# Where VectorE takes the reciprocal in an attention head loop

### Which function is being tuned?

```python
def _attn(xq, xc, Wq, Wk, Wv, Wo, bo):
    q = (xq @ Wq).reshape(B, N, HEADS, D_HEAD)
    k = (xc @ Wk).reshape(B, S, HEADS, D_HEAD)
    v = (xc @ Wv).reshape(B, S, HEADS, D_HEAD)
    scores = jnp.einsum('bnhd,bshd->bhns', q, k) * scale
    attn = jax.nn.softmax(scores, axis=-1)
    out = jnp.einsum('bhns,bshd->bnhd', attn, v).reshape(B, N, HEADS * D_HEAD)
    return out @ Wo + bo
x = _attn(_ln(x, g1, b1), _ln(x, g1, b1), Wq1, Wk1, Wv1, Wo1, bo1) + x
x = _attn(_ln(x, g2, b2), context, Wq2, Wk2, Wv2, Wo2, bo2) + x
x = _geglu_ff(_ln(x, g3, b3), Wp, bp, Wf, bf) + x
```

### Which lines change?

In the head loop of VectorE the reciprocal of head h is written in front of the maximum of head h+2 instead of behind it. Nothing else is changed.

```diff
             rmsnorm(1)
             maximum(1)
             for h in range(NH2):
+                inverse(h)
                 if h + 2 < NH2:
                     maximum(h + 2)
-                inverse(h)
                 if h >= 1:
                     probs_out(h - 1)
                 if h == 1:
```

### What did one profiled run look like?

How to read it: one execution, slowest core, us unless ns; L and a number is a source line. 1 busy time by engine, 2 the same in 40 slices (tenths; PEclk the granted TensorE clock), 3 DMA queues, 4 the chain that set the end, 5 groups by cost and what they waited for, 6 DMA issues and landing times. The chain is left out here.

```text
span 414.8 us, 5308 instructions; the slowest of 8 cores (412.4 to 414.8 us)
## 1 busy us (share of the span) xinstructions
PE 373.7 (90%) x1646; PEld 247.3 (60%) x1646; DVE 344.6 (83%) x374; ACT 275.8 (66%) x636; POOL 291.1 (70%) x190
## 2 busy tenths in 40 slices
PE   8927999999999999999999978899899999988896
PEld 4514565566565665656656656687466555646675
DVE  2489989999999999999999999994666787567824
ACT  3598499498498498498588678642856455435543
POOL 2058999999999999999999798774344455413300
PEclk9966999999999999999999989899999999999999
DMA  5489299199398099189077679100800000000000
GB/s 105 143 209 265 51 253 270 33 217 272 82 244 254 6 213 267 31 216 261 34 187 237 197 216 284 53 1 5 275 2 0 2 1 2 0 2 0 1 2 25
DMA packets 22903, 50.96 MB, mean 123 GB/s; under 512 B 3126, under 2 KB 11930, under 8 KB 22876
## 3 DMA queue, kind: packets, MB, share of 16 engines
q1 hardware_dynamic: 22876, 50.63, 45.2%
HBM read 48.99 MB, written 1.64 MB: 122 GB/s over the span
## 5 line engine op out<-in xcount | busy, mean ns | idle before, releaser
L323 POOL TENSOR_TENSOR hs<-hs,Cb 128x960 f32<-128x960 f32 (+1 forms) x96 | 180.7, 1911 | 13.3 <-DVE hs L627 11.7
L827 PE MATMUL psY<-hs,eye 128*128 128x320 f32 (+1 forms) x512 | 143.6, 429 | 0.0
L627 DVE TENSOR_TENSOR_SCAN hs<-dA,psB 128x960 f32<-128x960 f32 (+1 forms) x72 | 130.5, 1838 | 0.7 <-ACT dA L451 0.6
L827 PEld LDWEIGHTS psY<-hs,eye 128*128 128x128 f32 x512 | 98.8, 195 | 36.9 <-issue 4.1
L451 ACT ACTIVATE dA<-dt,A 128x319 f32<-128x319 f32 x184 | 86.5, 547 | 0.0
L607 DVE TENSOR_TENSOR psB<-Bb,psV 128x960 f32<-128x960 f32 (+1 forms) x70 | 67.7, 997 | 1.1
L1041 POOL TENSOR_TENSOR pr<-pr,rinv 128x512 f32<-128x512 f32 x32 | 33.3, 1042 | 41.9 <-DVE rinv L1487 41.8
L311 POOL TENSOR_TENSOR dB<-Bb,dtu 128x960 f32<-128x960 f32 x24 | 53.4, 2223 | 4.0 <-DMA Bb<-bc_rows 4.0
L627 DVE TENSOR_TENSOR_SCAN hs<-psB,dB 128x960 f32<-128x960 f32 x24 | 51.6, 2151 | 0.8 <-ACT psB L451 0.5
L1358 ACT ACTIVATE pr<-at_S,nmax 128x256 f32<-128x256 f32 x64 | 29.8, 474 | 18.7 <-DVE nmax L1481 18.7
L1493 DVE COPY prT<-at_T 128x512 f32<-128x512 f32 x32 | 22.0, 687 | 20.9 <-PE at_T L1128 20.8
(11 more groups left out here) (190 smaller groups left out, 515.5 us busy)
## 6 DMA issues: line engine op xcount, KB each, us to landing
Bb<-bc_rows SPq DMA_DIRECT2D x38, 480.0 KB, 8.4
Cb<-bc_rows SPq DMA_DIRECT2D x30, 480.0 KB, 12.6
Cb<-bc_rows SPq DMA_DIRECT2D x10, 384.0 KB, 11.4
Bb<-bc_rows SPq DMA_DIRECT2D x7, 160.0 KB, 9.9
big<-in_ip SPq DMA_DIRECT2D x8, 128.0 KB, 5.6
big<-in_cw SPq DMA_DIRECT2D x2, 512.0 KB, 6.4
wo<-in_wo SPq DMA_DIRECT2D x2, 512.0 KB, 6.4
G<-g_rows SPq DMA_DIRECT2D x2, 512.0 KB, 6.4
```

Source lines behind the costliest of these rows:

```text
L323: nc.gpsimd.tensor_tensor(hs[:, r, 0:n, t0:], hs[:, r, 0:n, t0:], Cb[:, U % 2, n0:n0 + n, t0:], ALU.mult).then_inc(z_done, 1)
L627: nc.vector.tensor_tensor_scan(hs[:, (U * NP + i) % HRING, 0:n].rearrange("p n t -> p (n t)"), decays, drive, 0.0, ALU.mult, ALU.add).then ...
L827: last = nc.tensor.matmul(psY[:, t0:T], eye[:], hs[:, (U * NP + i) % HRING, m, t0:], start=False, stop=(n0 + m == NS - 1))
```

### What were the times without the change?

| what | value |
|---|---|
| median of 3 runs | 418.68 us (418.33 to 419.35) |
| profiled execution | 416.65 us, span of its slowest core 414.8 us |
| spans of the 8 cores | 412.4 to 414.8 us |
| busy, whole span: PE / DVE / ACT / POOL | 90% / 83% / 66% / 70% |
| stretch 338 to 350 us (12 us): PE / DVE / ACT / POOL busy | 10.65 / 8.87 / 7.61 / 6.64 us |
| granted TensorE clock from 292 us on | 1.00 of full speed |
| reciprocals (L1487) | 32, from 292.7 to 362.8 us, 156 ns median |

### Did it help?

Faster: a run takes 1.0% less time than it did.

The changed kernel took 413.68 us (median of 6 runs, 413.15 to 414.36) against 417.64 us for the kernel before in the same comparison (six runs, 416.07 to 419.35): ratio 0.9898, 95% interval 0.9875 to 0.9922. That is faster by 1.0%, about 4.3 us (the two medians are 4.0 us apart). When the pair was compared again later, beside the experiments, the ratio was 0.9945 (0.9921 to 0.9969), about 2.3 us. All times and ratios here leave out the six executions in which one die ran for long stretches at a lower clock and which took 438 us or more.

The account below looks back on a forecast made before the run. The prediction took TensorE to set the pace of the head loop, at times waiting for GpSimd's probabilities. Waits of 3.1 us less 0.44 gave 2.7 us, and 418.7 - 2.7 = 416.0 us, range 415.2 to 417.3.

Parts of the forecast that it names:

- the reciprocal fits into VectorE's idle time, and the maximum loses next to nothing: Head loop, late periods: reciprocal runs before 343.78, GpSimd starts at least 0.6 us earlier, maximum loses at most 0.16 us.
- the gain of the late periods reaches the end: Behind the head loop TensorE leads on without waiting for a clock or transfer, so all 2.7 us shorten the end.
- the wait of the very first transposes is only partly won: Start of head loop: head 0's reciprocal slips in after the first of two maxima, winning some 0.57 of 1.01 us.
- The sum of the waits, 2.7 us: Head loop: transposes wait 3.1 us for GpSimd in six places; less 0.44 us not won, 2.7 us gained.
- The starting point, 418.7 us: Whole kernel: the time before the change, from which the 2.7 us were subtracted to get 416.0 us.
- The strongest way to the other side: Head loop: early reciprocals wait for late exponentials, losing 0.3 us in a few pairs, about 420 us; slower by over 0.3%: 0.03.

### Why was the forecast right in its mechanism and off in its time?

**The main cause of the gain.** TensorE sets the pace of the head loop and stood still, 3.1 us in six places, for probabilities that GpSimd could not yet multiply, because the reciprocal stood behind a maximum that it does not need. With the reciprocal in front this wait is 0.4 us in one place, and the attention phase, from its first product X to its first output y, takes 117.1 us instead of 120.0 on every core. With the new order in heads 0 to 3 alone it takes 119.2 us, in heads 16 to 31 alone 117.9 us, and in heads 4 to 15 alone, where the transposes never waited for GpSimd, 120.0 us. This is shown.

**That the reciprocal fits into VectorE's idle time, and the maximum loses next to nothing: right.** The forecast had GpSimd start at least 0.6 us earlier. VectorE had idled 0.37 us until the scores came; in the period shown the reciprocal now lies there and the maximum still starts as soon as the scores are ready, after 0.29 us of idle time. GpSimd's product starts 0.95 us after the scores on TensorE (341.47 to 342.42) instead of 2.00 us (342.62 to 344.62), so 1.05 us earlier. Between 338 and 350 us TensorE is busy 12.00 of 12 us on the slowest core of the changed kernel, against 10.65 before.

One reading in this step was wrong and changed nothing. The exponentials said to end at 343.03 are those of the next head. The head whose reciprocal starts at 344.39, and whose transposes start at 345.81, had its exponentials done at 341.77, in the kernel before:

```profile
341.57 0.20 ACT L1358 ACTIVATION_READ_ACCUMULATOR pr<-at_S,nmax 128x1 f32 x1
```

So the reciprocal came 2.62 us after the values that it needs, and it could move for more than the forecast said.

**That the gain of the late periods reaches the end: right.** From the transposes of head 24 on, TensorE's transposes and attend matmuls start 2.9 us earlier against X than before, and so does the first output y.

**That the wait of the very first transposes is only partly won: right.** Two maxima stood in front of the reciprocal there and one still does. The forecast was 0.57 us of 1.01; it was 0.60, and 0.41 us are left.

**The sum of the waits, 2.7 us: too small by 0.2 us.** It took the idle time that the profile notes as the time lost. Each removed wait of 0.46 us gave 0.50 us. The timeline of the kernel before on core 4, and after it that of the changed kernel on core 7, show why:

```profile
344.27 1.08 PE L1144 MATMUL at_O<-prT,v 128*64 128x256 f32 x8
...
345.81 0.63 PE L1128 MATMUL at_T<-eye,pr 128*128 128x128 f32 x4 [0.46 <-POOL pr L1041]
...
346.37 1.14 PE L1116 MATMUL at_S<-k,q 64*128 64x256 f32 x8
```

```profile
339.87 1.08 PE L1144 MATMUL at_O<-prT,v 128*64 128x256 f32 x8
...
340.88 0.66 PE L1128 MATMUL at_T<-eye,pr 128*128 128x128 f32 x4
...
341.47 1.14 PE L1116 MATMUL at_S<-k,q 64*128 64x256 f32 x8
```

An attend group is noted as 1.08 us in both, but with nothing to wait for, the transposes start 1.01 us after it. So they started 345.81 - 344.27 - 1.01 = 0.53 us late, 0.07 us more than the noted 0.46; some 0.03 us come back within the transposes, since the scores follow 0.56 us after their start instead of 0.59. Net 0.50 us. The starts of all transposes and attends against X, before and after, averaged over the eight cores, give the gain place by place: 0.60 us at head 0, 0.20 at head 3 (0.16 noted), 0.60 at head 17 (0.60 noted), 0.46 at head 20 (0.42 noted), 0.50 each at heads 22 and 24 (0.46 noted). Another 0.04 us came at head 19, where the profile notes no wait at all. In the kernel before, core 4:

```profile
338.81 1.04 POOL L1041 TENSOR_TENSOR pr<-pr,rinv 128x512 f32<-128x512 f32 x1 [0.79 <-DVE rinv L1487]
338.86 1.14 PE L1116 MATMUL at_S<-k,q 64*128 64x256 f32 x8
...
340.00 0.63 PE L1128 MATMUL at_T<-eye,pr 128*128 128x128 f32 x4
```

These transposes start 1.14 us after the scores, when GpSimd's product is done (339.85), and after the change 1.07 us after them: a short wait, hidden by the noted end of the scores. Together the places give 2.9 us. The Trainium skill says (page "Perfetto Trace Analysis", section "Tensor Engine Instruction (MATMUL, LD_WEIGHTS)") that the profiler computes TensorE's end times instead of observing them. The 1.08 us noted against the 1.01 us of spacing between starts agree with it.

**The starting point, 418.7 us: the step that failed.** The gain was taken off a median of three runs, 418.33 to 419.35, as if that were the kernel's time. The three runs added to them in the comparison took 416.07, 416.83 and 416.95 us, and in 31 later executions the same kernel took 415.60 to 418.45 us with a median of 416.56: 2.1 us lower. A warning lay at hand: the profiled execution before the change took 416.65 us, 2.0 us less than that median. 416.56 - 2.9 = 413.7 us, and 413.68 was measured. So of the 2.3 us by which 416.0 was too high, 2.1 are the starting point and 0.2 the sum. That the corrected sum meets the measured time to 0.1 us is luck: compared again, the changed kernel had a median of 415.17 us. The range reached down only 0.8 us below the forecast, though runs of the same kernel differ by more.

**Why the first comparison showed 4.3 us.** The comparison that gave 413.68 us had six runs of each kernel. Those of the kernel before held three above 418.3 us, two of them above all of the 31 later ones, and those of the changed kernel held none above 414.4. Why the runs fell so stays open. When the two were compared again, the changed kernel also had a lower heap (five executions, 413.07 to 413.54) and a higher one (six, 415.17 to 416.25), and was 2.3 us ahead. The span averaged over the eight cores and all executions was 413.52 us for the kernel before in the second comparison, and for the changed kernel 410.78 us in the first and 410.75 in the second: 2.7 and 2.8 us less. The phase from X to y gives 2.9 us, so next to nothing is left for an effect outside it. With the reciprocal moved in the twelve middle heads alone, the time ratio was 1.0005 and the mean core span 0.0 us off.

**The strongest way to the other side did not come.** It was feared that a reciprocal in front would wait for late exponentials and hold up maxima and with them the next exponentials. VectorE's waits for exponentials in front of reciprocals did grow from 0.2 us (one) to 4.0 us (six, up to 1.4 us). None of it reached TensorE, since the maximum behind it serves a head two steps on: TensorE's waits for `prT` stayed at 1.5 us in three places.

### What carries over to other kernels?

In a software pipeline, on an engine that takes its instructions in the written order, as VectorE did here, put the short instruction that releases the next engine ahead of the long one that serves a later step; the gain is the idle time of the engine that sets the pace just behind that chain, and only where the trace shows such idle time. Add the waits up place by place, and take the loss per wait from the spacing of starts with and without a wait rather than from noted ends. Take the gain off a starting point with as wide a range as repeated runs of the kernel have, and judge a change of under 1% by the stretch that it touches, which here repeated to 0.1 us while the total moved by 2 to 3 us.

### What did the runs show that was not expected?

The attention phase repeats to 0.1 us, but the cores enter it up to 3.3 us apart within one execution of the changed kernel. The cores view, and the X row of core 7 (its y starts at 408.9, so its stretch is 117.0 us; core 4 has X at 288.6 and y at 405.7):

```profile
core 4: 409.3 us, clock 0.979
...
core 7: 412.6 us, clock 0.973
```

```profile
L1454 DVE SCALAR_TENSOR_TENSOR X<-H,vec,hrs x1: 485/485/485, 291.9 to 291.9; 128x256 f32<-128x256 f32 x1
```

The stretches at the end of the Mamba phase, first core 4, then core 7 (busy us and counts of PE, PEld, DVE, ACT and POOL, granted clock, DMA share, GB/s):

```profile
250.00:260.00 10.00, 6.71 (x26) 5.07 (x25) 9.87 (x7) 7.92 (x21) 10.00 (x6) 0.89 0.75 235
254.00:258.00 4.00, 1.60 (x6) 1.12 (x7) 3.89 (x4) 2.56 (x8) 4.00 (x3) 0.98 0.84 216
260.00:270.00 10.00, 9.22 (x40) 7.67 (x39) 10.00 (x10) 5.07 (x12) 5.97 (x5) 0.94 0.00 0
```

```profile
250.00:260.00 10.00, 5.63 (x23) 4.16 (x23) 9.10 (x7) 6.74 (x17) 6.13 (x5) 0.91 0.79 235
254.00:258.00 4.00, 0.38 (x2) 0.29 (x2) 3.87 (x4) 2.92 (x7) 1.57 (x3) 1.00 0.57 220
260.00:270.00 10.00, 9.42 (x33) 7.32 (x32) 10.00 (x10) 6.70 (x17) 9.44 (x6) 0.75 0.33 105
```

Core 7 was granted a mean of 0.75 of the full clock from 260 to 270 us, that is, half of the time at 1.2 GHz and half at 2.4 GHz; core 4 was granted 0.94. On both the clock fell at about 258 us; worked out from the means of the two 10 us stretches, it stayed at the lower level for 3.4 us on core 4 and for 6.8 us on core 7. In the 4 us before, TensorE had been busy 1.60 us on core 4 and 0.38 us on core 7, and core 7's DMA was still moving data after 260 us.

Part of the lateness was there before the clock fell. Three VectorE rows that write the gated output yg, of core 4, and then of core 7, with the wait that core 4 does not have:

```profile
244.19 0.40 DVE L577 TENSOR_TENSOR yg<-sz,psY 128x256 f32<-128x256 f32 x1
255.19 0.41 DVE L577 TENSOR_TENSOR yg<-sz,psY 128x256 f32<-128x256 f32 x1
270.48 0.39 DVE L577 TENSOR_TENSOR yg<-sz,psY 128x256 f32<-128x256 f32 x1
```

```profile
245.17 0.40 DVE L577 TENSOR_TENSOR yg<-sz,psY 128x256 f32<-128x256 f32 x1
250.77 1.16 DVE L607 TENSOR_TENSOR psB<-Bb,psV 128x960 f32<-128x960 f32 x1 [0.97 <-DMA Bb<-bc_rows]
257.24 0.41 DVE L577 TENSOR_TENSOR yg<-sz,psY 128x256 f32<-128x256 f32 x1
273.75 0.39 DVE L577 TENSOR_TENSOR yg<-sz,psY 128x256 f32<-128x256 f32 x1
```

Core 7 is 1.0 us behind at 245 us, 2.1 us at 257 us, after VectorE waited 0.97 us for a transfer, and 3.3 us at 274 us, after the stretch at the lower clock. Over the 31 executions of the kernel before, the four core spans with a mean clock below 0.97 average 416.6 us, and the 164 with 0.977 or more average 413.1 us. How much of the last 1.2 us the lower clock costs was not tested, and core 4 of the kernel before had 414.8 us at 0.979, so the clock is not all of it.
